# A four-layer graph network on one core: ScalarE's exponential ahead of its diagonal in the attention stage, and every eighth edge tile by product in the second and third edge phases

## The chip, the cores and the metric

The kernel runs on one core of a Trainium2 chip. The metric is the device time of one execution in microseconds, smaller is better. The names of the engines: TensorE (PE, and PEld for its weight loads), VectorE (DVE), ScalarE (ACT), GpSimd (POOL) and SyncE (SP), which only issues DMAs here.

## What is computed

3125 nodes with 64 features and 103125 edges, sorted by destination. Four layers follow each other, each with a residual and a layer norm. Cut to what matters here:

```python
def layer0(x, src, dst, edge_attr_16):          # attention over the edges
    h = (x @ W_node).reshape(n, H, HD)
    attn = a_src_node[src] + a_dst_node[dst] + edge_attr_16 @ W_edge
    attn = where(attn >= 0, attn, 0.2 * attn)
    attn_max = zeros((n, H)).at[dst].max(attn)
    attn = exp(attn - attn_max[dst])
    attn = attn / (zeros((n, H)).at[dst].add(attn)[dst] + 1e-8)
    out = zeros((n, H, HD)).at[dst].add(h[src] * attn[:, :, None])
    ...
def layer2(x, src, dst, edge_attr):             # three edge phases, l = 0, 1, 2
    for l in range(3):
        m = relu(concatenate([x[src], edge_attr]) @ msg_W[l] + msg_b[l])
        aggr = segment_sum(m, dst, n) * inv_cnt
        x = l2norm(relu(concatenate([aggr, x]) @ agg_W[l] + agg_b[l]))
        if l < 2:
            edge_attr = relu(concatenate([x[src], x[dst], edge_attr]) @ edge_W[l] + edge_b[l])
```

Layers 1 and 3 multiply node features with the adjacency counts, three times each.

## The kernel before, in words

The edges are cut into 202 tiles of 512 (128 partitions times J = 4). Since they are sorted by destination, one tile's destinations lie in a window of W = 20 nodes, and a tile's sums over destinations are products with a one-hot matrix of 128 x 20 that are added into an accumulator in SBUF at the window's base. The rows of the sources come by indirect DMA from a table in HBM: four gathers on GpSimd for each tile, one for each J.

Every stage over the edges is written as a software pipeline (`pipeline`, L39). Each engine has a list of steps with lags: in turn T it runs, in the order of the list, step s for tile T minus its lag. Tiles, buffers and semaphores go around a ring of R, and the body of R turns is a hardware loop. The order within a turn is thus written out by hand for each engine; between engines only semaphores count.

**Attention stage** (`attention_phase`, R = 10). VectorE's turn is add_counts, exponent, mask_maxima, attend, merge, take_maxima, reduce, weigh, build, add (L676 and L677). `exponent` (L656) writes the argument of the exponential; `reduce` (L631) takes the maxima of the masked scores over 512 columns; `weigh` (L661, L663) copies the exponentials and multiplies the rows by them. ScalarE's turn is take_index (L688), evacuate (L707, L710), stack_maxima (L716, the diagonal matrix of the maxima), exponential (L723, L725), source_rows (L696, L701). GpSimd gathers a tile's rows once `take_index` has copied its indices. TensorE turns tiles, computes scores, and in `turn` and `turn_masked` also has filler products (`stay_awake`, L740).

**Edge phases A, B and C** (`edge_phase`, for l = 0, 1, 2). A turns the edge features of a tile (two transposes on TensorE, L1594 and L1595, then ScalarE's copy, L1533), multiplies them with the message weights, adds the gathered rows, and scatters. B has in front of this the update of the edge features (L = 1: update, add_sources, relu_new, turn_new, evacuate_new), and its SP stores the turned new features of each tile into `features` (keep_features, L1358), 128 KB a tile. C loads them from there (`known`, L1352) and turns nothing but the one-hot.

A few tiles are not gathered but taken *by product*: the node features, split into three bf16 parts, stand in SBUF, and 100 matmuls with one-hot matrices of 128 x 512 (25 blocks of nodes, times 4) pick the rows (pick_mixed, L1694). VectorE makes each of the 25 one-hot blocks by comparing the sources, spread over the partitions by TensorE (sources_mixed, L1650), with the numbers of the nodes (compare_mixed, L1456), and collects the result (collect_mixed, L1465). TensorE turns it (turn_picked), ScalarE evacuates it (evacuate_picked), and the update and the message get one more product each (L1614, L1635). In B and C the program runs in TURNS = 12 turns over a ring of R = 6, the last of the twelve (`by_product`) is the tile by product, and the blocks of its one-hot are spread over BUSY = 8 turns, three or four in each, in three sets of tiles. So 16 of the 202 tiles go by product. GpSimd skips such a tile.

SP loads ahead of use: `load` waits until the tile R places before has been turned. In B it also brings the counts for layer 3 back into SBUF (load_counts), in 32 pieces.

## Time and profile before

| | us |
|---|---|
| median of 3 runs | 4752.5 (4752.48 to 4753.97) |
| profiled execution | 4746.36 |
| its span, first to last instruction | 4744.0 |
| mean granted TensorE clock | 0.875 |
| busy: TensorE | 3790.1 (80%) |
| busy: VectorE | 3080.0 (65%) |
| busy: GpSimd | 2869.5 (60%) |
| busy: ScalarE | 1784.3 (38%) |

The attention stage lies at about 107 to 1295 us of the span, phase A at 1560 to 2435, B at 2519 to 3460, C at 3547 to 4485; layers 1 and 3 stand between and behind. The span is the core's time between its first and last instruction, and the time of the execution is a few us more. Busy is the time in which an engine had an instruction running; a share over the whole span mixes stages with different limits.

### The profile page before, as it was taken

The page shows a single profiled execution, that of the slowest core. Times are in us where ns is not written, and L with a number is a line of the kernel's source. Part 1 is how long each engine was busy: PE and PEld are TensorE (multiplying, and loading weights), DVE is VectorE, ACT ScalarE, POOL GpSimd, SP SyncE. Part 2 cuts the span into 40 slices and gives each one's busy share as a digit, 9 for nine tenths or more (in the row PEclk, how much of TensorE's full clock was granted, in tenths as well). Part 3 has the DMA queues.
Part 4 walks back from the last instruction along what each step waited for, and adds up shares of the span by engine and source line. Part 5 has one row for each costly group of instructions (what it writes and reads, how often), then busy time and mean ns, then how long its engine had stood idle before and what let it go on. Part 6 is the DMA issues. An engine that isn't in the chain of part 4 may idle for free. (4 is left out here: it accounts for less than half of the span.)

```text
span 4744.0 us, 112637 instructions
## 1 busy us (share of the span) xinstructions
PE 3790.1 (80%) x31716; PEld 3277.2 (69%) x31716; DVE 3080.0 (65%) x9537; ACT 1784.3 (38%) x6130; POOL 2869.5 (60%) x3020
## 2 busy tenths in 40 slices
PE   2888888888768677777777888888878888888777
PEld 1666666666667566666656787888757887788667
DVE  5777777777765677777746655666445665556365
ACT  0555555555421445455313333333322333333220
POOL 0776666666400677777735777777717777777500
PEclk9898899999878899999967989898858888888779
DMA  1111111111100222222204444444423322323200
GB/s 30 35 32 30 30 30 30 30 30 30 25 1 4 65 70 70 71 71 71 70 23 131 126 127 123 123 127 125 122 65 88 87 85 85 86 84 87 61 1 9
DMA packets 372118, 307.17 MB, mean 65 GB/s; under 512 B 187487, under 2 KB 319563, under 8 KB 371933
## 3 DMA queue, kind: packets, MB, share of 16 engines
q0 software_dynamic: 95744, 148.65, 12.7%
q1 hardware_dynamic: 273154, 155.72, 11.5%
q8 instruction: 89, 1.46, 0.1%
q10 hardware_dynamic: 3034, 0.56, 0.1%
q14 instruction: 97, 0.79, 0.1%
HBM read 256.37 MB, written 48.27 MB: 64 GB/s over the span
## 5 line engine op out<-in xcount | busy, mean ns | idle before, releaser
L575 POOL DMA_INDIRECT s_rows<-table,s_index x808 | 790.1, 978 | 361.6 <-issue 292.8
L1076 PE MATMUL ps_p<-parts,adj 128*128 128x192 bf16 (+1 forms) x3750 | 333.9, 249 | 67.1 <-DVE parts L1154 64.4
L1076 PEld LDWEIGHTS ps_p<-parts,adj 128*128 128x128 fp8e4 x3750 | 320.9, 118 | 80.0 <-issue 40.9
L696 ACT ACTIVATE s_away<-iota_p,src_neg 128x128 f16<-128x128 f16 x808 | 257.8, 389 | 0.7
L758 PE MATMUL ps_counts<-s_ohkey,s_ohsrc 128*128 128x500 f16 x808 | 217.0, 393 | 50.4 <-issue 49.9
L604 DVE TENSOR_SCALAR s_ohkey<-iota_key,s_key 128x500 f16<-128x500 f16 x808 | 228.9, 344 | 0.0
L740 PE MATMUL ps_turned<-iota_key,iota_p 128*128 128x256 f16 x1212 | 195.1, 305 | 37.5 <-PEq L134 37.5
L716 ACT ACTIVATE s_mdiag<-stack_id,s_mcol 80x20 f32<-80x20 f32 x202 | 62.8, 311 | 424.0 <-DVE s_mcol L631 424.0
L1396 POOL DMA_INDIRECT e_rows0C<-table_c,e_index0C x136 | 129.0, 948 | 81.0 <-ACT e_index3C L1517 40.8
L740 PEld LDWEIGHTS ps_turned<-iota_key,iota_p 128*128 128x128 f16 x1212 | 132.6, 110 | 61.5 <-issue 37.6
L625 DVE TENSOR_TENSOR adj<-adj,ps_counts 128x500 f32 x202 | 134.5, 666 | 54.6 <-issue 52.5
L799 PEld LDWEIGHTS ps_sums<-s_oh,s_msg 128*69 128x69 f32 x1616 | 135.6, 156 | 34.6 <-DVE acc L671 27.1
L1396 POOL DMA_INDIRECT e_rows0B<-src_table,e_index0B x136 | 130.0, 956 | 41.9 <-issue 38.7
L1396 POOL DMA_INDIRECT e_rows3C<-table_c,e_index3C x136 | 129.6, 953 | 41.4 <-issue 39.3
L1396 POOL DMA_INDIRECT e_rows2B<-src_table,e_index2B x136 | 129.4, 951 | 41.4 <-issue 40.5
L1396 POOL DMA_INDIRECT e_rows2C<-table_c,e_index2C x136 | 129.2, 950 | 41.4 <-issue 41.1
L1396 POOL DMA_INDIRECT e_rows1B<-src_table,e_index1B x136 | 129.0, 948 | 41.4 <-issue 38.1
L1396 POOL DMA_INDIRECT e_rows3B<-src_table,e_index3B x136 | 128.6, 946 | 41.4 <-issue 40.5
L1396 POOL DMA_INDIRECT e_rows1C<-table_c,e_index1C x136 | 128.6, 945 | 41.4 <-issue 38.4
L1396 POOL DMA_INDIRECT e_rows4B<-src_table,e_index4B x132 | 125.6, 952 | 40.2 <-issue 37.5
L1396 POOL DMA_INDIRECT e_rows4C<-table_c,e_index4C x132 | 124.8, 945 | 40.2 <-issue 38.1
L799 PE MATMUL ps_sums<-s_oh,s_msg 128*69 128x20 f32 x1616 | 143.6, 225 | 4.2 <-DVE acc L671 1.3
(974 smaller groups left out, 13192.0 us busy)
## 6 DMA issues: line engine op xcount, KB each, us to landing
s_rows<-table,s_index POOLq DMA_INDIRECT x808
adj<-turned_counts SPq DMA_DIRECT2D x32, 312.5 KB
s_ea<-in_edge_attr_dram SPq DMA_DIRECT2D x201, 32.0 KB
e_ea0B<-in_edge_attr_dram SPq DMA_DIRECT2D x34, 128.0 KB
e_ea1B<-in_edge_attr_dram SPq DMA_DIRECT2D x34, 128.0 KB
e_ea2B<-in_edge_attr_dram SPq DMA_DIRECT2D x34, 128.0 KB
features<-e_featT_0B SPq DMA_DIRECT2D x34, 128.0 KB, 1.9
features<-e_featT_1B SPq DMA_DIRECT2D x34, 128.0 KB
```

The costliest lines, as they stand in the source:

```text
L575: pool.indirect_dma_start(rows[q][:, j, :], None, table0, bass.IndirectOffsetOnAxis(ap=index[q][:, j:j + 1], axis=0)).then_inc(rows_in[q], 16)
L604: ins = dve.tensor_scalar(ohkey[q][j][:, :], G.iota_key[:, :], key[:, bass.ds(t, 1), j], None, ALU.is_equal)
L625: dve.tensor_tensor(window, window, ps_a[:, 0:S.NB * W], ALU.add).then_inc(adj_ok, 1)
L696: ins = act.activation(away[q][:, j, :], G.iota_p[:, :], ACT.Abs, bias=G.src_neg[:, bass.ds(t, 1), j])
L716: act.activation(mdiag[q][:, :], G.stack_id[0:H * W, :], ACT.Identity, scale=mcol[q][:, 0:1]).then_inc(mdiag_ok, 1)
L740: pe.matmul(out, G.iota_p[:, :], G.iota_key[:, 0:columns], start=True, stop=True)
L758: ins = pe.matmul(ps_a[:, 0:S.NB * W], ohsrc[q][:, j, :], ohkey[q][j][:, :], start=(j == 0), stop=(j == J - 1))
L799: ins = pe.matmul(ps_w[0:C0 + 1, 0:W], msg[q][:, j, :], oh[q][:, j, :], start=(j == 0), stop=(j == J - 1))
L1076: ins = pe.matmul(ps[n % NPS][:, 0:n_cols], weights[:, b, m * P:(m + 1) * P], parts[(k - 1) % 2][:, b, 0:n_cols], start=(b == 0), stop=(b ...
L1396: pool.indirect_dma_start(rows[q][:, j, :], None, table, bass.IndirectOffsetOnAxis(ap=index[q][:, j:j + 1], axis=0)).then_inc(rows_in[q], 16)
```

## The change

In the attention stage ScalarE's list of steps has the exponential in front of the diagonal, and all its lags but that of the index are one larger. That is all there.

In the edge phases: B and C run in 8 turns over a ring of 8, the last by product, with five blocks of one-hot in each of BUSY = 5 turns and two sets of tiles for them; three of the eight `winbd` buffers lie in a tile that is idle meanwhile (`G.y`). The collecting reduction is at the end of VectorE's turn and no longer at its head. Phase A stores its turned edge features tile by tile (`features0`), and B loads them turned, as C did before. The counts come back in 25 pieces. 25 tiles of 202 go by product in B and C, 177 are gathered.

```diff
-                pipeline(act, S.T, [(0, take_index), (3, evacuate), (5, stack_maxima), (9, exponential), (2, source_rows)], R)
+                pipeline(act, S.T, [(0, take_index), (4, evacuate), (10, exponential), (6, stack_maxima), (3, source_rows)], R)
...
-        R = 7 if counts else 6
-        TURNS = 2 * R if mixed else R
+        R = 7 if counts else 8 if mixed else 6
+        TURNS = R
...
+        in_idle = lambda q: idle[0:JW, (3 + q) * C:(4 + q) * C].rearrange("p (j c) -> p j c", j=J)
+        winbd = per_level(lambda k: ring(lambda q: in_idle(q) if mixed and q < 3 else sb(f"e_winbd{k}_{q}", [JW, J, D], F32)))
...
-            LAST, BUSY = TURNS - 1, 8
+            LAST, BUSY = TURNS - 1, 5
...
-            hot = [sb(f"e_hot{b}", [P, J, P], BF16) for b in range(3 * PER)]
+            hot = [sb(f"e_hot{b}", [P, J, P], BF16) for b in range(2 * PER)]
...
-                    place[b] = hot[(turn_number % 3) * PER + k]
+                    place[b] = hot[(turn_number % 2) * PER + k]
             compared = lambda q, i: BUSY * i + q
+            COLLECT, TURN = BUSY, BUSY + 1
...
-            PIECES = TURNS // R
-            CHUNKS = (S.T - 1) // R - 1
+            CHUNKS = (S.T - 1) // R
...
-                pipeline(sp, S.T, [(0, load)] + ([(R - 1, keep_features)] if keep is not None else []) +
+                pipeline(sp, S.T, [(0, load)] + ([(R - 1 if L else 4, keep_features)] if keep is not None else []) +
...
-                    if not (isinstance(i, int) and compared(q, i) < 3):
-                        dve.wait_ge(picked, compared(q, i) - 2)
+                    if q == 0 and later(t, TURNS):
+                        dve.wait_ge(picked, compared(0, i))
+                    elif q > 1:
+                        dve.wait_ge(picked, compared(q, i) - 1)
...
-                    if q == BUSY + 1 and not absent(t, q):
+                    if q == COLLECT and not absent(t, q):
...
-                pipeline(dve, S.T, ([(message_at // 2, collect)] if parts is not None else []) + ([(0, collect_mixed)] if mixed else []) +
+                pipeline(dve, S.T, ([(message_at // 2, collect)] if parts is not None else []) + [] +
                          halves([(sources_at[k], add_sources(k)) for k in range(L)] + [(message_at, add_message), (1, build), (add_at, add)]) +
-                         ([(0, compare)] if parts is not None else []) + ([(0, compare_mixed)] if mixed else []), TURNS, windows, stop)
+                         ([(0, compare)] if parts is not None else []) + ([(0, compare_mixed), (0, collect_mixed)] if mixed else []), TURNS, windows, stop)
...
+                        if keep is not None and L == 0 and later(t, R):
+                            act.wait_ge(kept[q], 16 * i)
+                            act.sem_inc(keeping, 1)
                         act.copy(featT[0][q][:, :], ps_t[:, 0:C]).then_inc(featT_ok[0], 1)
...
-    features = nc.dram_tensor("features", (S.T * P, J * D), F32, kind="Internal").ap()
+    features = [nc.dram_tensor(f"features{l}", (S.T * P, J * D), F32, kind="Internal").ap() for l in (0, 1)]
...
-                                edge_phase(nc, S, G, "AB"[l], src_table[l], dst_table[l], [wt["edge0"]][:l], wt[f"msg{l}"], edge_attr_64,
-                                       keep=features if l else None, counts=None if l else (adj_by_block, turned_dram),
+                                edge_phase(nc, S, G, "AB"[l], src_table[l], dst_table[l], [wt["edge0"]][:l], wt[f"msg{l}"], None if l else edge_attr_64,
+                                       known=features[0] if l else None, keep=features[l], counts=None if l else (adj_by_block, turned_dram),
```

The first place is ScalarE in the loop of the attention stage, from the index copy of one turn on (`s_index`), first before and then with the change. L716 is the diagonal, L723 and L725 are the exponential.

```order
L688 COPY s_index<-src_i 128x4
L706 REGISTER_ALU
L707 COPY s_ohT<-ps_turned 80x128
L710 COPY s_eaT<-ps_turned 64x128
L716 ACTIVATE s_mdiag<-stack_id,s_mcol 80x20
L723 ACTIVATE s_arg<-s_arg 128x16
L725 ACTIVATE s_msg<-s_arg 128x4x4
```

```order
L688 COPY s_index<-src_i 128x4
L706 REGISTER_ALU
L707 COPY s_ohT<-ps_turned 80x128
L710 COPY s_eaT<-ps_turned 64x128
L723 ACTIVATE s_arg<-s_arg 128x16
L725 ACTIVATE s_msg<-s_arg 128x4x4
L716 ACTIVATE s_mdiag<-stack_id,s_mcol 80x20
```

The exponential's two instructions now stand in front of the diagonal, and no instruction came or went.

The second place is VectorE in the loop of phase C, one turn in which it compares, before and with the change (`e_hot` are the one-hot blocks, `ps_srcC` the spread sources).

```order
L1423 TENSOR_TENSOR e_new0_1C<-ps_u0C,e_rows4C 128x256
L1479 TENSOR_TENSOR e_msg0C<-ps_mC,e_rows3C 128x256
L485 TENSOR_TENSOR e_oh0C<-rel,window 128x80
L1411 TENSOR_TENSOR e_winbd0_0C<-e_win0C,blockmask 80x256
L1487 ISA
L1487 TENSOR_TENSOR acc<-acc,ps_wC 64x20
L1456 TENSOR_SCALAR e_hot0C<-ps_srcC,node_number 128x512
L1456 TENSOR_SCALAR e_hot1C<-ps_srcC,node_number 128x512
L1456 TENSOR_SCALAR e_hot2C<-ps_srcC,node_number 128x512
```

```order
L1426 TENSOR_TENSOR e_new0_2C<-ps_u0C,e_rows2C 128x256
L1484 TENSOR_TENSOR e_msg1C<-ps_mC,e_rows1C 128x256
L485 TENSOR_TENSOR e_oh4C<-rel,window 128x80
L1414 TENSOR_TENSOR e_winbd0_4C<-e_win4C,blockmask 80x256
L1492 ISA
L1492 TENSOR_TENSOR acc<-acc,ps_wC 64x20
L1461 TENSOR_SCALAR e_hot0C<-ps_srcC,node_number 128x512
L1461 TENSOR_SCALAR e_hot1C<-ps_srcC,node_number 128x512
L1461 TENSOR_SCALAR e_hot2C<-ps_srcC,node_number 128x512
L1461 TENSOR_SCALAR e_hot3C<-ps_srcC,node_number 128x512
L1461 TENSOR_SCALAR e_hot4C<-ps_srcC,node_number 128x512
```

Five comparisons stand behind the same six instructions in place of three, and there are such turns five times in eight and not eight times in twelve.

The third place is TensorE in phase B, before and with the change, behind the picks of a turn (`ps_tB` is what is turned, `e_eaB` the edge features, `e_ohB` the one-hot).

```order
L1592 MATMUL ps_tB<-ident,e_oh1B 80x128
L1594 MATMUL ps_tB<-ident,e_ea1B 128x128
L1595 MATMUL ps_tB<-ident,e_ea1B 128x128
L1633 MATMUL ps_mB<-weights,e_featT1_5B 128x128
L1635 MATMUL ps_mB<-y 128x128
```

```order
L1593 MATMUL ps_tB<-ident,e_oh2B 80x128
L1641 MATMUL ps_mB<-weights,e_featT1_0B 128x128 x2
L1617 MATMUL ps_u0B<-y,e_ohT2B 128x128
L1618 MATMUL ps_u0B<-weights,e_featT0_2B 128x128
L1617 MATMUL ps_u0B<-y,e_ohT2B 128x128
```

The two transposes of the edge features are gone; `y` in L1617 is the window buffer that lies in the idle tile.

## Rows read from the trace of the kernel before

**Rows 1.** Busy time by stage: us, then busy of PE, PEld, DVE, ACT, POOL, clock, DMA share
```profile
400.00:1200.00 800.00, 675.45 (x4982) 518.56 (x4981) 614.15 (x2626) 415.17 (x1520) 531.49 (x553) 0.91 0.15 30
...
2620.00:3380.00 760.00, 655.14 (x5771) 611.64 (x5770) 462.51 (x1199) 279.16 (x1024) 575.49 (x606) 0.91 0.43 126
3640.00:4400.00 760.00, 650.64 (x5446) 600.43 (x5446) 461.14 (x1199) 238.77 (x858) 575.06 (x608) 0.86 0.30 86
```

**Rows 2.** Waits, attention stage, 400 to 1200 us: engine, tile, line, releaser: us, times, longest
```profile
DVE ps_vector L661 <- ACT s_msg L725: 98.2, 123, 0.8
```

**Rows 3.** Timeline of all engines, attention stage: start, length, instruction, [idle before, releaser]
```profile
601.88 0.16 DVE L656 TENSOR_TENSOR s_arg<-ps_spread,s_rows 128x16 f32<-128x16 f32 x1
...
603.40 0.67 DVE L631 TENSOR_REDUCE s_mcol<-ps_masked 80x1 f32<-80x512 f32 x1
604.17 0.31 ACT L716 ACTIVATE s_mdiag<-stack_id,s_mcol 80x20 f32<-80x20 f32 x1 [2.30 <-DVE s_mcol L631]
...
604.87 0.18 DVE L661 COPY ps_vector<-s_msg 128x16 f32<-128x16 f32 x1 [0.80 <-ACT s_msg L725]
```

**Rows 4.** Timeline of DVE, 20 tiles apart at the same place of the pattern
```profile
571.96 0.18 DVE L661 COPY ps_vector<-s_msg 128x16 f32<-128x16 f32 x1 [0.80 <-ACT s_msg L725]
...
687.98 0.18 DVE L661 COPY ps_vector<-s_msg 128x16 f32<-128x16 f32 x1 [0.80 <-ACT s_msg L725]
```

**Rows 5.** Timeline of POOL, nine gathers of the attention stage, first and last
```profile
607.37 0.94 POOL L575 DMA_INDIRECT s_rows<-table,s_index  x1 [0.30 <-issue]
...
617.36 0.94 POOL L575 DMA_INDIRECT s_rows<-table,s_index  x1 [0.30 <-issue]
```

**Rows 6.** Timeline of PE, the same instruction of three successive turns, attention stage
```profile
599.14 0.20 PE L785 MATMUL ps_maxima<-s_mdiag,blockmask 80*4 80x20 f32 x2 [0.89 <-ACT s_mdiag L716]
...
604.63 0.20 PE L785 MATMUL ps_maxima<-s_mdiag,blockmask 80*4 80x20 f32 x2 [0.89 <-ACT s_mdiag L716]
...
610.48 0.21 PE L785 MATMUL ps_maxima<-s_mdiag,blockmask 80*4 80x20 f32 x2
```

**Rows 7.** Windows of PE alone: busy, count, granted clock, DMA share, GB/s
```profile
605.00:608.40 3.40, 3.40 (x16) 0.51 0.10 21
3671.00:3689.00 18.00, 18.00 (x187) 1.00 0.33 96
```

**Rows 8.** Waits of DVE, phase C, 3640 to 4400 us
```profile
DVE e_new_1C L1423 <- DMA e_rows4C<-table_c,e_index4C: 57.2, 16, 4.1
DVE e_new_0C L1423 <- DMA e_rows3C<-table_c,e_index3C: 53.2, 17, 3.8
DVE e_new_2C L1423 <- DMA e_rows2C<-table_c,e_index2C: 47.6, 14, 3.7
...
DVE e_new_2C L1423 <- DMA e_rows5C<-table_c,e_index5C: 13.4, 12, 1.8
DVE e_new_0C L1423 <- DMA e_rows0C<-table_c,e_index0C: 12.5, 13, 1.1
```

**Rows 9.** Timeline of DVE, phase C, a turn with comparisons
```profile
3824.67 0.42 DVE L1423 TENSOR_TENSOR e_new_1C<-ps_u0C,e_rows4C 128x256 f32<-128x256 f32 x1 [3.88 <-DMA e_rows4C<-table_c,e_index4C]
...
3825.92 0.74 DVE L1456 TENSOR_SCALAR e_hot0C<-ps_srcC,node_number 128x512 bf16<-128x512 f32 x1
...
3827.24 0.73 DVE L1456 TENSOR_SCALAR e_hot2C<-ps_srcC,node_number 128x512 bf16<-128x512 f32 x1
```

**Rows 10.** Timeline of PE, phase C: one turn with three blocks, from L1609 to the next L1609
```profile
3675.48 0.49 PE L1609 MATMUL ps_u0C<-e_winbd_2C,e_ohT2C 80*128 80x128 f32 x2
...
3676.69 0.33 PE L1694 MATMUL ps_g0C<-node_partsC,e_hot8C 128*128 128x192 bf16 x2
...
3677.68 0.27 PE L1585 MATMUL ps_tC<-ident,e_oh3C 128*80 128x128 f32 x1
...
3678.90 0.49 PE L1609 MATMUL ps_u0C<-e_winbd_3C,e_ohT3C 80*128 80x128 f32 x2
```

**Rows 11.** The page's DMA issues: KB each, median us to landing
```profile
features<-e_featT_0B SPq DMA_DIRECT2D x34, 128.0 KB, 1.9
```

More of the change, by code:

```diff
@@ L1254, in three @@
         def three(f):
+            if TURNS % 4 == 0:
+                return [f(q) for q in range(4)] * (TURNS // 4)
             made = [f(q) for q in range(3 + TURNS % 3)]
@@ L1266, in edge_phase @@
         win = ring(lambda q: sb(f"e_win{q}", [JW, L * D], F32)) if L else None
-        winbd = per_level(lambda k: ring(lambda q: sb(f"e_winbd{k}_{q}", [JW, J, D], F32)))
+        idle = G.y[:, :, :].rearrange("p b c -> p (b c)")
+        in_idle = lambda q: idle[0:JW, (3 + q) * C:(4 + q) * C].rearrange("p (j c) -> p j c", j=J)
+        winbd = per_level(lambda k: ring(lambda q: in_idle(q) if mixed and q < 3 else sb(f"e_winbd{k}_{q}", [JW, J, D], F32)))
         new = per_level(lambda k: three(lambda q: sb(f"e_new{k}_{q}", [P, J, D], F32)))
@@ L1283, in edge_phase @@
             mixed_parts, w_spread, w_bias = mixed
-            LAST, BUSY = TURNS - 1, 8
+            LAST, BUSY = TURNS - 1, 5
             cuts = [(S.NB * k) // BUSY for k in range(BUSY + 1)]
             PER = max(cuts[k + 1] - cuts[k] for k in range(BUSY))
-            hot = [sb(f"e_hot{b}", [P, J, P], BF16) for b in range(3 * PER)]
+            hot = [sb(f"e_hot{b}", [P, J, P], BF16) for b in range(2 * PER)]
             ps_src, ps_g = pb("ps_src"), [pb(f"ps_g{k}") for k in (0, 1)]
             src_now = sb("e_src_now", [P, J], F32)
-            idle = G.y[:, :, :].rearrange("p b c -> p (b c)")
             picked_x, picked_xT = idle[:, 0:C].rearrange("p (j c) -> p j c", j=J), idle[:, C:2 * C]
@@ L1325, in edge_phase @@
         kept = each_turn(lambda q: sem(f"e_kept{q}_")) if keep is not None else None
+        keeping = sem("e_keeping_")
         def before(sems, q, i, amount):
@@ L1366, in load_counts @@
                 def load_counts(t, q, i):
-                    piece = i * PIECES + q // R
-                    if q % R == 0 and not (isinstance(piece, int) and piece >= CHUNKS):
+                    if q == 0 and not (isinstance(i, int) and i >= CHUNKS):
                         n = S.NB * S.NP // CHUNKS
-                        sp.dma_start(reload[1][:, bass.ds(piece * n, n)], reload[0][:, bass.ds(piece * n, n)]).then_inc(reloaded, 16)
-                pipeline(sp, S.T, [(0, load)] + ([(R - 1, keep_features)] if keep is not None else []) +
+                        sp.dma_start(reload[1][:, bass.ds(i * n, n)], reload[0][:, bass.ds(i * n, n)]).then_inc(reloaded, 16)
+                pipeline(sp, S.T, [(0, load)] + ([(R - 1 if L else 4, keep_features)] if keep is not None else []) +
                          ([(6, store_counts)] if counts else []) + ([(R, load_counts)] if reload else []), TURNS, stop=stop)
@@ L1512, in take_index @@
                         return
-                    if later(t, R):
+                    if later(t, R) and not by_product(q):
                         taken, amount = before(rows_in, q, i, 16 * J)
@@ L1698, in turn_picked @@
                 def turn_picked(t, q, i):
-                    if q == BUSY + 2 and not absent(t, q):
+                    if q == TURN and not absent(t, q):
                         pe.wait_ge(collected, i + 1)
@@ L1921, in gnn_program @@
                                 edge_phase(nc, S, G, "C", table_c, target_table_c, [wt["edge1"]], wt["msg2"], None,
-                                           known=features, mixed=mixed)
+                                           known=features[1], mixed=mixed)
                             nc.end_ifs()
```

## The prediction, made before the changed kernel ran

> **What bounds the kernel now.** I read the stage table first (busy time and granted clock of four stretches, one inside each long stage), then who waited for whom in the attention stage, then single rows in order of time.
>
> In the attention stage no engine is full: of 800 us VectorE is busy 614, TensorE 675 and GpSimd 531 [rows 1]. So a loop of waits sets the pace, and one wait dominates on VectorE: it stood 98.2 us, 123 times, for ScalarE's exponential [rows 2]. The rows of one tile show why [rows 3]. VectorE writes the exponential's argument at 601.88, and ScalarE is free from 601.87 (604.17 less its 2.30 of idling). But ScalarE's next instruction in its order is the diagonal, which waits for VectorE's reduction of 603.40; it starts at 604.17, the exponential comes behind it, and VectorE, done with the reduction at 604.07, starts its copy of the weights only at 604.87, after 0.80 us of idling for the exponential. VectorE waits for itself through ScalarE, once a tile. Copies at the same place of the pattern are 116.02 us apart, and 20 tiles lie between [rows 4]: 5.80 us a tile. A plain tile takes 5.49 us (599.14 to 604.63) [rows 6]; the rest is what the loop of 10 tiles costs at its edges.
>
> In the edge phases B and C GpSimd is the bound. It is busy 575 of 760 us in both [rows 1], yet it has no pause: where it has work, its gathers start 1.25 us apart, 0.94 busy and 0.30 of step (nine starts from 607.37 to 617.36, seven of them between the rows shown) [rows 5]. Four gathers make a tile: 5.0 us. At that pitch an engine that never pauses is busy 0.94 of 1.25, 75%, and 575 of 760 us is 76%: GpSimd doesn't pause in B and C. For the 186 tiles that are gathered it needs 930 us. VectorE stands waiting for such rows, 57.2, 53.2, 47.6, 13.4 and 12.5 us in 760 us of C [rows 8].
>
> **The change, part by part.** *Exponential ahead of the diagonal.* No instruction is added. The argument is there at 602.04 and ScalarE is free; diagonal and exponential together took 0.70 (604.17 to 604.87) [rows 3], so the exponential alone is over by 602.8, more than 1.2 us before VectorE wants it; the wait of 0.80 goes in each tile: 20 times 0.80 off 116.02 leaves 100.0, or 5.0 us a tile, 4.69 in a plain one. Behind the exponential stands the diagonal, which waits for a reduction that comes later anyway, so it loses nothing. The index copy moves one tile further ahead, which gives GpSimd one more tile of lead and costs nothing.
>
> What is late next? GpSimd's floor is 4 times 1.25, also 5.0. TensorE has 5.49 less 0.89 of waiting for the diagonal, 4.6 at most, at full clock. At half clock it took 5.85 from 604.63 to 610.48, with no wait before the latter [rows 6]; the clock of 605.0 to 608.4 was 0.51, the 1.2 GHz level [rows 7]. The stage's mean clock is 0.91 [rows 1], so 18% of the time is at the lower level, 3.6 of 20 tiles. Each now costs up to 5.85 less 4.69, 1.16 us; buffers between the engines hold some of it, and I take 0.8: 3 us in 20 tiles. That gives 103, 5.15 us a tile. Over 202 tiles the gain is 202 times (5.80 less 5.15): **131 us**. Bounds: 162 us with nothing lost to the clock or GpSimd; 61 us if the tile stops at 5.5.
>
> Could VectorE's work itself hold GpSimd up? In this stage the gathers run beside VectorE's four f16 comparisons of each tile (L604), and the nine from 607.37 on, almost two tiles long, kept 1.25 us [rows 5]. The Trainium skill, "SBUF — State Buffer", section "SBUF: two separate sides", says that a VectorE instruction in a two-port mode holds GpSimd off for its whole length; by that rule a denser VectorE would push the gathers apart and the stage would gain nothing. The trace doesn't agree for these gathers.
>
> *Every eighth tile by product in B and C.* Products go from 16 to 25 of 202 tiles, gathered tiles from 186 to 177. Nine tiles of 5.0 are 45 us off GpSimd in each phase. The other side is that 25 comparisons now fall in 8 turns and not in 12. In turns of 12 GpSimd needed 11 times 5.0, 55.0 us; in turns of 8 it needs 35.0, against 36.7 for 8 tiles before. VectorE in 55.0 us of C: busy 461.14/760 of it, 33.4 [rows 1]; waiting for rows 183.9/760 of it, 13.3 [rows 8]; the other 8.3 is waiting for TensorE and short gaps. Four plain turns less are 4 times 1.25, from the add of 3824.67 to the first comparison of 3825.92 [rows 9]. So VectorE keeps 28.4 busy, and with all 8.3 of the waiting 36.7: exactly the pace before, no gain. That is the upper bound of the cycle. The lower is GpSimd's 35.0. Those waits should shrink: a turn with five comparisons takes 1.25 and five times 0.66 (3825.92 to 3827.24 are two) [rows 9], 4.6 us, and TensorE at full clock took 3.42 for a turn with three blocks, 0.99 of it for the blocks (3676.69 to 3677.68) [rows 10]; with two more it is 4.1. So it is ahead of VectorE in the busy turns while its clock is full, and it idles less than before. I take 35.5, nearer to GpSimd, for both phases: 1.2 times 25 groups, **30 us each**, 60 in all. Bounds: 0 and 45 each; below 0 in the last rival.
>
> The comparison's wait is now for the turn two before, with two sets of tiles for the three, and the collecting reduction stands behind the last comparison. Queued behind either are the next turn's adds; TensorE and GpSimd wait for those, but GpSimd has four tiles of index lead, some 20 us, so one late turn costs nothing.
>
> *Stored turned features.* B no longer turns its edge rows: two transposes and one ScalarE copy fewer a tile, on engines that aren't the bound. I count 0, covered by the gathers; were TensorE the bound, it would be a gain. Phase A sends 128 KB a tile more from SP. The same store took 1.9 us to land in B [rows 11], and ScalarE waits for it only seven tiles later, 35 us. SP's next loads stand behind it, five tiles ahead of use. 0 us; bounds 0 and plus 5.
>
> **Sum.** 131, 30 and 30 off the profiled execution's 4746.4 us (span 4744.0) give 4555. The runs shown have a median of 4752.5, 6 us above; against it the forecast is **4561 us**. A measurement of this kernel tells about 0.2% from no change, 9.5 us.
>
> **Rivals.** *Everything hidden comes free.* GpSimd paces all three stages at 5.0 us a tile: 162 and twice 45, 4500 us. For it: the pitch holds wherever GpSimd has work [rows 1, 5]. Against: 5.0 is VectorE's limit too, and two equal limits seldom reach either. 16%.
>
> *The edge phases gain nothing.* VectorE keeps all its waiting and the group of eight stays at 36.7: 4752.5 less 131, 4621 us. For it: the sum above is a tie; C's clock was 0.86 [rows 1]. Against: TensorE's idle time shrinks. 17%.
>
> *The attention stage stops at 5.5.* TensorE at half clock, whose transposes stand ahead of ScalarE's evacuation and so of the exponential, holds VectorE. 61 and 60 off: 4631 us. For it: the 5.85 us turn [rows 6]; against: only a fifth of the tiles run at that clock. 9%. If denser comparisons pushed the gathers apart after all, the tile would stay at 5.80: 4692 us, 2%.
>
> *Slower: TensorE's clock in the edge phases.* A group of eight has, at full clock, 8 turns of 2.43 (3.42 less 0.99), 25 blocks of 0.33 and, as an estimate, 2 us for the product's own transposes and matmuls: 29.7. At the lower level it is twice that, 59. If TensorE ran low for half of that work, the group would take 44.6, and 50 groups times 7.9 are 395 us, 4752.5 less 131 plus 395: 5017 us. It decides the sign from a group of 39.3 us, a third of the work at the lower level. For it: C already has the lower level for 28% of its time [rows 1]. Against: from 3671 to 3689 TensorE was busy 18.00 of 18 us and kept 1.00 [rows 7], and the change makes the stretches without pause longer. 4%. The Trainium skill, "TensorE: Matmul & The Clock Gate", section "What's actually happening", has the clock low by default and released by activity; by it the denser phase would keep the higher level, and the trace so far agrees.
>
> **How the numbers follow.** The forecast has 50%, the rivals 16, 17, 9, 2 and 4, and 2 are left for no change at all. Faster: 94%; same: 2%; slower: 4%. The range runs from 4495, just below the free rival, to 4640, past the next two, and leaves out the 4692 case, the slower one and the tails.
>
> **What would show it.** Right: the wait of VectorE for the exponential gone and 20 tiles of attention in 101 to 105 us, the stage near 1060 us; gathers in B and C from first to last in some 895 us, with waits for rows down to 1 or 2 us a group. Wrong in the first part: the 0.80 comes back before another instruction of VectorE, or the wait for the index returns on GpSimd. Wrong in the second: gaps on GpSimd before gathers (it waits for an index or a message), VectorE waiting at the collecting reduction or for messages, and a granted clock below 0.86 in C. Phase A longer than 870 us would mean that the stores aren't free.

## The result, and the profile after

The changed kernel takes 4549.0 us (median of 4 runs, 4546.95 to 4559.76), against 4753.2 us before on the same chip: a ratio of 0.9575, 95% interval 0.9558 to 0.9591. Forecast were 4561 us. The profiled execution took 4549.42 us, its span is 4547.6.

The stages of the changed kernel, in windows: us, then busy time of PE, PEld, DVE, ACT and POOL, granted clock, DMA share and GB/s. They answer to [rows 1].

```profile
400.00:1000.00 600.00, 532.69 (x4260) 426.44 (x4258) 525.78 (x2249) 349.32 (x1302) 454.00 (x480) 0.94 0.18 35
...
2400.00:3160.00 760.00, 675.84 (x6444) 630.61 (x6445) 593.71 (x1433) 247.98 (x897) 577.70 (x599) 0.96 0.44 128
3400.00:4160.00 760.00, 676.71 (x6475) 631.10 (x6473) 592.97 (x1433) 248.46 (x898) 578.07 (x598) 0.96 0.30 86
```

In the attention stage GpSimd issued 480 gathers in 600 us, one every 1.25 us: it doesn't pause any more. TensorE's clock rose in all three stages. In B and C VectorE is 78% busy, where it was 61%.

The waits of VectorE and of GpSimd in the attention stage after the change, 400 to 1000 us (engine, tile, line, releaser: us, times, longest), answer to [rows 2].

```profile
DVE adj L625 <- issue: 33.0, 12, 4.4
DVE s_mrep L645 <- DVE maxima L638: 19.6, 118, 0.2
DVE ps_vector L661 <- ACT s_msg L725: 9.1, 14, 1.2
...
POOL s_rows L575 <- issue: 128.0, 420, 0.3
POOL s_rows L575 <- DVE s_msg L663: 16.8, 55, 0.3
```

The wait for the exponential is down from 98.2 us in 800 to 9.1 in 600. GpSimd's idle times are all 0.3, its step between two gathers. One tile of the stage, in the timeline of VectorE and ScalarE, answers to [rows 3].

```profile
602.21 0.16 DVE L656 TENSOR_TENSOR s_arg<-ps_spread,s_rows 128x16 f32<-128x16 f32 x1
...
603.73 0.67 DVE L631 TENSOR_REDUCE s_mcol<-ps_masked 80x1 f32<-80x512 f32 x1
604.33 0.15 DVE L661 COPY ps_vector<-s_msg 128x16 f32<-128x16 f32 x1
...
603.00 0.22 ACT L723 ACTIVATE s_arg<-s_arg 128x16 f32<-128x16 f32 x1
603.25 0.22 ACT L725 ACTIVATE s_msg<-s_arg 128x16 f32<-128x16 f32 x1
604.50 0.31 ACT L716 ACTIVATE s_mdiag<-stack_id,s_mcol 80x20 f32<-80x20 f32 x1 [1.03 <-DVE s_mcol L631]
```

The exponential ends at 603.47, while VectorE is still at other work, and VectorE's copy (L661) starts at 604.33, as the reduction ends, without a wait. The diagonal comes after it. Copies 20 tiles apart, at the place of the pattern behind the step from one body of ten turns to the next, answer to [rows 4]: 100.79 us, 5.04 a tile.

```profile
571.52 0.16 DVE L661 COPY ps_vector<-s_msg 128x16 f32<-128x16 f32 x1
...
672.31 0.16 DVE L661 COPY ps_vector<-s_msg 128x16 f32<-128x16 f32 x1
```

Where the time went is read most easily from the first and last gather of each stage, in the timeline of POOL. All times are us.

| | attention | A | B | C |
|---|---|---|---|---|
| before | 109.1 to 1258.9, 1149.8 | 1560.7 to 2429.9, 869.2 | 2519.7 to 3451.9, 932.2 | 3547.3 to 4478.3, 931.0 |
| changed | 108.9 to 1127.4, 1018.5 | 1420.1 to 2299.5, 879.4 | 2389.9 to 3288.2, 898.3 | 3383.3 to 4282.5, 899.1 |

So the attention stage's gathers gained 131.3 us, and what follows it started 140.6 us earlier: the drain behind the last gather is 9.3 shorter, as VectorE no longer trails GpSimd by as much (its last multiplication of rows, L663, stands at 1151.35, 24 us behind the last gather; before it was 33). A lost 10.2 us. B gained 33.9 and C 31.9. The rest is the same within 1 us. The spans differ by 196.4 us, the medians by 204.2: the profiled execution of before (4746.36) lay 7 us below its median, this one at its own.

VectorE's longest waits in B after the change, 2400 to 3160 us, answer to [rows 8], which are C's; C's are within 2 us of these.

```profile
DVE y L1470 <- PE ps_g1B L1702: 51.9, 21, 4.0
DVE e_new_2B L1426 <- DMA e_rows6B<-src_table,e_index6B: 43.0, 17, 4.3
...
DVE e_new_1B L1426 <- DMA e_rows5B<-src_table,e_index5B: 14.3, 9, 1.9
```

The first is the collecting reduction of the product, which waits for TensorE's picks, 2.4 us a group of eight; the others are waits for rows.

### The profile page after: what moved, and what is told of

Read it like the earlier page. It is cut to its first block and busy times, and to the rows that moved or that the text cites. A ratio compares the mean times of both kernels' runs of the same rounds, so it can differ in the third digit from the quotient of the medians.

```text
span 4547.6 us, 118014 instructions
## 1 busy us (share of the span) xinstructions
PE 3718.7 (82%) x33436; PEld 3266.1 (72%) x33436; DVE 3371.4 (74%) x10023; ACT 1731.6 (38%) x5964; POOL 2808.4 (62%) x2947
## 3 DMA queue, kind: packets, MB, share of 16 engines
q0 software_dynamic: 93440, 143.92, 12.7%
## 5 line engine op out<-in xcount | busy, mean ns | idle before, releaser
L604 DVE TENSOR_SCALAR s_ohkey<-iota_key,s_key 128x500 f16<-128x500 f16 x808 | 243.3, 362 | 0.0
L740 PE MATMUL ps_turned<-iota_key,iota_p 128*128 128x256 f16 x1212 | 178.3, 287 | 37.4 <-PEq L134 37.4
L716 ACT ACTIVATE s_mdiag<-stack_id,s_mcol 80x20 f32<-80x20 f32 x202 | 62.6, 310 | 212.6 <-DVE s_mcol L631 211.1
L1399 POOL DMA_INDIRECT e_rows0B<-src_table,e_index0B x104 | 99.8, 960 | 70.5 <-ACT e_index3B L1522 39.1
L1399 POOL DMA_INDIRECT e_rows0C<-table_c,e_index0C x104 | 98.9, 951 | 71.0 <-ACT e_index3C L1522 39.6
L758 PEld LDWEIGHTS ps_counts<-s_ohkey,s_ohsrc 128*128 128x128 f16 x808 | 72.5, 107 | 93.4 <-issue 50.5
L631 DVE TENSOR_REDUCE s_mcol<-ps_masked 80x1 f32<-80x512 f32 x202 | 136.0, 673 | 0.6 <-PE ps_masked L776 0.4
L1399 POOL DMA_INDIRECT e_rows0A<-src_table,e_index0A x116 | 109.5, 944 | 42.6 <-issue 32.5
L701 ACT ACTIVATE s_ohsrc<-s_away 128x512 f16<-128x512 f16 x202 | 127.2, 630 | 16.9
L1399 POOL DMA_INDIRECT e_rows3A<-src_table,e_index3A x116 | 110.0, 949 | 37.6 <-issue 31.4
L1399 POOL DMA_INDIRECT e_rows4A<-src_table,e_index4A x116 | 109.6, 945 | 36.4 <-issue 35.8
L1399 POOL DMA_INDIRECT e_rows2A<-src_table,e_index2A x116 | 109.9, 948 | 35.3 <-issue 33.2
```

The source lines that it names most:

```text
L604: ins = dve.tensor_scalar(ohkey[q][j][:, :], G.iota_key[:, :], key[:, bass.ds(t, 1), j], None, ALU.is_equal)
L631: dve.reduce_max(mcol[q][:, :], ps_m[0:H * W, :], axis=AX.X).then_inc(mcol_ok, 1)
L701: act.activation(ohsrc[q][:, :, :], away[q][:, :, :], ACT.Relu, bias=1.0, scale=-1.0).then_inc(src_ok, 1)
L716: act.activation(mdiag[q][:, :], G.stack_id[0:H * W, :], ACT.Identity, scale=mcol[q][:, 0:1]).then_inc(mdiag_ok, 1)
L740: pe.matmul(out, G.iota_p[:, :], G.iota_key[:, 0:columns], start=True, stop=True)
L758: ins = pe.matmul(ps_a[:, 0:S.NB * W], ohsrc[q][:, j, :], ohkey[q][j][:, :], start=(j == 0), stop=(j == J - 1))
```

## The experiments

Each kernel was timed beside the kernel before, on the same chip. In the diffs only the lines that matter are shown.

**1 to 4. Which half brings what, and which part of the attention stage's edit.** The first three put only the attention stage's order into the kernel before: the whole line, only the order, only the lags. The fourth is the changed kernel with the old line.

```diff
 kernel before: [(0, take_index), (3, evacuate), (5, stack_maxima), (9, exponential), (2, source_rows)]
+e1_attention:  [(0, take_index), (4, evacuate), (10, exponential), (6, stack_maxima), (3, source_rows)]
+e2_swap:       [(0, take_index), (3, evacuate), (9, exponential), (5, stack_maxima), (2, source_rows)]
+e3_lag:        [(0, take_index), (4, evacuate), (6, stack_maxima), (10, exponential), (3, source_rows)]
```

> The kernel before with ScalarE's new order of the attention stage alone (exponential ahead of the diagonal, and the index copy one tile further ahead). If the two halves of the change add up, it takes the stage's 131 to 141 us: 4612 to 4622 us. If the attention stage gains only together with something of the edge phases, it is above 4640.

> The kernel before with the exponential put ahead of the diagonal and nothing else: the index copy stays where it was. Theory (VectorE waited for itself through the diagonal, the index costs nothing): 4610 to 4630 us, and VectorE's wait of 98 us for the exponential gone. Rival (GpSimd's tile of lead is half of the gain): 4680 us or more, with pauses of GpSimd for an index.

> The kernel before with the index copy one tile further ahead of the rest and the diagonal still ahead of the exponential. Theory: 4753 us within 10, VectorE's wait for the exponential near 98 us. Rival (the lead on the index is what counts): below 4700.

> The changed kernel with the attention stage's order of before: only the edge phases are changed. From the gathers of the changed kernel (A plus 10 us, B minus 34, C minus 32): 4753 less 56, 4697 us, 4685 to 4705. Rival (part of what the whole change gave beyond the attention stage's own 131 us came from there too): 4680.

Measured: e1 4606.7 us, ratio 0.9702 (0.9686 to 0.9718), 146 below before by the medians and 142 by the ratio; e2 4613.8, 0.9713 (0.9697 to 0.9729), 139 below; e3 4751.4, 0.9995 (0.9986 to 1.0005), no difference; e4 4686.0, 0.9868 (0.9852 to 0.9885), 66 below by the medians and inside its range. VectorE's waits in the attention stage, 400 to 1200 us, first of e2 and then of e3:

```profile
DVE ps_vector L661 <- ACT s_msg L725: 13.1, 20, 1.2
```

```profile
DVE ps_vector L661 <- ACT s_msg L725: 111.0, 139, 0.8
```

The swap alone does it. The index copy one tile further ahead alone does nothing, as its theory had it, and nothing shows that it brings something on top of the swap, though e1 is 7 us below e2. In the profiles their attention stages are as long (gathers 1017.5 and 1017.8 us from first to last), and C's last gather stands at 4336.7 us in both. The 8 us between their spans (4602.7 and 4610.6) lie behind it: in e2 VectorE takes the last tile's rows 8.8 us after that gather, with a wait for TensorE ahead of it, in e1 after 3.2 us. The granted clock from 4300 to 4340 us, in the last part of C, was 0.50 in e2 and 0.63 in e1, and neither edit touches this part.

The two halves add up: by the ratios 3.0% and 1.3% are 4.3%, and the whole change brought 4.25%. The 146 us of e1 lie 5 above the range that was expected for it, which had the drain's 9 us in it. They are a difference of medians; between the profiled executions of e1 and of the kernel before it is 141.4 (4604.97 and 4746.36), as the stages give.

**5 and 6. What made A longer.** e5 puts only the stored features into the kernel before; e7 takes A's stores out of the changed kernel.

```diff
 e5_stored, on the kernel before:
-    ... edge_attr_64, keep=features if l else None, ...
+    ... None if l else edge_attr_64, known=features[0] if l else None, keep=features[l], ...
+                        if keep is not None and L == 0 and later(t, R):
+                            act.wait_ge(kept[q], 16 * i)
+                            act.sem_inc(keeping, 1)
                         act.copy(featT[0][q][:, :], ps_t[:, 0:C]).then_inc(featT_ok[0], 1)
 e7_no_store, on the changed kernel:
-    known=features[0] if l else None, keep=features[l],
+    known=edge_attr_64[0:S.TF * CH, :].rearrange("(r j) c -> r (j c)", j=J) if l else None, keep=features[1] if l else None,
```

> The kernel before with the stored turned features alone: phase A stores them, phase B loads them in place of the edge rows and turns nothing but the one-hot; ring, share of products and attention stage stay. Theory (GpSimd's gathers pace both phases, so the transposes that go were hidden): B within 3 us of its 932, and A 0 to 10 us longer than its 869, 4750 to 4763 us in all. Rival (the edge phases gained by the dropped transposes and copy): B shorter by 20 us or more, below 4735.

> The changed kernel without phase A's stores; phase B loads the same number of bytes from the edge rows themselves, unturned, so what it computes from them is other data. If the stores are what made A 10 us longer (879 against 869 from its first gather to its last): A 869, 4539 us. If it is TensorE's clock in that execution: A stays between 872 and 880, 4549 us within 4.

Measured: e5 4774.4 us, ratio 1.0043 (1.0029 to 1.0057), slower by more than its theory allowed; A 879.8, B 937.0, C 931.8 from first to last gather. e7 4542.8 us, 0.9567 (0.9544 to 0.9590); A 868.3, B 899.7, C 899.7. So the stored features alone cost 0.4%, 20 us, and A's part of it, 11 us, comes and goes with the stores. Of the rest the profile shows 5 us more in B, whose gathers became longer (51 over 1.0 us, where it was 20; their extra length alone is what B grew by, as in 10 to 12: 937.0 less 12.1 is 924.9, and before 932.2 less 7.4 is 924.8); the remainder it doesn't show, as its execution was the fastest of e5's five. The rival of e5, a gain by dropped transposes, fell: B had GpSimd for its bound and gained nothing. That leaves how the stores cost A 11 us, since they land in time. The timelines point to it. In the changed kernel, GpSimd pauses six times in A, three of them where a group of seven turns begins (in e5 six of seven). One of these, POOL first, then TensorE's transposes and ScalarE's copy of the same time:

```profile
2147.92 0.94 POOL L1399 DMA_INDIRECT e_rows5A<-src_table,e_index5A  x1 [0.30 <-issue]
2150.69 0.94 POOL L1399 DMA_INDIRECT e_rows0A<-src_table,e_index0A  x1 [1.83 <-ACT e_index0A L1522]
...
2147.14 0.27 PE L1603 MATMUL ps_tA<-ident,e_ea3A 128*128 128x128 f32 x1
2147.55 0.37 ACT L1541 COPY e_featT_3A<-ps_tA 128x256 f32<-128x256 f32 x1 [1.94 <-PE ps_tA L1603]
```

The transposes end at 2147.41, the copy starts at 2147.55, 0.14 later. Over 81 tiles (1900 to 2250 us) the median is 0.14 in the changed kernel (the expectation of e10 has 0.15, from rounded times), and 0.04 in the kernel before (82 tiles) and in e7 (83). Between the transposes' wait and the copy the change put the wait for the store and a semaphore increment. This link lies in a loop (TensorE turns, ScalarE copies, TensorE multiplies, and the index copy stands behind it on ScalarE), and my reading is that this loop was nearly as long as GpSimd's 30 us for a group; no run measured its length. Six of GpSimd's steps are over 1.6 us long in A, and what they have above 1.25 comes to 9 us; before, none was.

**7. The same wait, put first.**

```diff
 e10_wait_first, on the changed kernel, in evacuate:
+                    if known is None and keep is not None and L == 0 and later(t, R):
+                        act.wait_ge(kept[q], 16 * i)
+                        act.sem_inc(keeping, 1)
                     act.wait_ge(turned, t + 1)
...
-                        if keep is not None and L == 0 and later(t, R):
-                            act.wait_ge(kept[q], 16 * i)
-                            act.sem_inc(keeping, 1)
                         act.copy(featT[0][q][:, :], ps_t[:, 0:C]).then_inc(featT_ok[0], 1)
```

> The changed kernel with ScalarE's wait for phase A's store moved ahead of its wait for the transposes, so that nothing stands between the transposes' end and the copy. The store itself stays. In the changed kernel the copy starts 0.15 us after the transposes' end (median of 81), without the stores 0.04. If this link is what made A longer: the gap returns to 0.04, A to 868 to 870 us from first to last gather, 4540 us in all. If the stores' traffic on the DMA rings did it: A stays at 879 and the kernel at 4549.

Measured: A 870.4 us, 9 less than in the changed kernel, and no pause of GpSimd in it. The five other kernels here that have the stores with the wait in its old place (e4, e8, e9, e11, e12) took 874.9 to 882.1 in A, and e13 below, with the wait first, 868.6. Less what its gathers last above 0.94 us each, A takes 865.1 us before, 875.6 changed and 865.3 in e10. The median of the gap over 82 tiles is 0.04 again. In e10:

```profile
2101.30 0.27 PE L1603 MATMUL ps_tA<-ident,e_ea3A 128*128 128x128 f32 x1
...
2101.61 0.37 ACT L1541 COPY e_featT_3A<-ps_tA 128x256 f32<-128x256 f32 x1 [1.84 <-PE ps_tA L1603]
```

The stores and their traffic are all still there, so they weren't the cause; the place of the wait was. In all, e10 took 4544.8 us (4533.7 to 4558.0, 5 runs; ratio 0.9559, 0.9543 to 0.9576): the 9 us are seen in the stage, not beyond doubt in the whole, whose runs scatter as widely here.

**8. How near the next bound is in the attention stage.**

```diff
 e8_three, on the changed kernel:
-                    for j in range(J):
+                    for j in range(J - 1 if later(t, R) else J):
```

> The changed kernel with three gathers of source rows in place of four for each tile of the attention stage after the first ten (a quarter of its source rows is left out). If GpSimd alone paces the stage now at four times 1.25 us, the tile falls to what VectorE and TensorE need, 4.5 to 4.8 us: 40 to 100 us less, 4450 to 4510 us. If VectorE or TensorE is as late as GpSimd at 5.0 us: 4535 us or more.

Measured: 4533.4 us, ratio 0.9538 (0.9522 to 0.9554), 16 below the changed kernel; gathers from first to last 988.5 us, 4.9 a tile. The waits of GpSimd, 400 to 1000 us:

```profile
POOL s_rows L575 <- DVE s_msg L663: 131.1, 106, 5.5
```

GpSimd now waits for VectorE's multiplication of the rows. The second expectation (4535 us or more) missed by 2 us, the first by 23: with a quarter of GpSimd's work gone the tile fell only from 5.04 to 4.89, so VectorE's chain stands 0.15 us behind GpSimd's. The two limits are nearly one, and the stage would gain little from fewer gathers alone.

**9. One product more often.** Every seventh tile by product, with the comparisons in four turns of seven.

```diff
 e9_seventh, on the changed kernel:
-        R = 7 if counts else 8 if mixed else 6
+        R = 7 if counts else 7 if mixed else 6
-            LAST, BUSY = TURNS - 1, 5
+            LAST, BUSY = TURNS - 1, 4
```

> The changed kernel with every seventh tile by product in B and C in place of every eighth (28 of 202 tiles, rings of seven, the comparisons in four turns of the seven). Three fewer gathered tiles are 15 us less for GpSimd in each phase if it stays the bound: 4519 us, 4515 to 4530. If VectorE, with the same 25 comparisons in seven turns, becomes the bound: 4550 us or more, with pauses of GpSimd.

Measured: 4799.3 us, ratio 1.0084 (1.0067 to 1.0101), 250 slower than with every eighth; B 1020.7 and C 1027.2 us. First GpSimd's, then VectorE's longest wait in B, 2500 to 3260 us:

```profile
POOL e_rows0B L1402 <- ACT e_index0B L1525: 95.1, 21, 7.1
```

```profile
DVE y L1473 <- PE ps_g1B L1705: 77.3, 21, 4.7
```

Once in a group VectorE stands 3.7 us before the collecting reduction, where TensorE still picks, and what is queued behind it comes late, up to the index for which GpSimd stands 4.5 us. The pauses of the second expectation came, and cost far more than its 4550 us; but it had VectorE itself for the bound, and VectorE, busy 565 of 760 us, waits for TensorE. The bound moved to the chain of the product. Which of the edits, the shorter group or the denser turns, does it was not taken apart.

**10 to 12. What keeps B and C 14 and 15 us above GpSimd's floor.** 707 steps of 1.25 us are 884, measured are 898.3 and 899.1. GpSimd doesn't pause; some gathers are longer. Here is one in the timeline, POOL and VectorE of the changed kernel in B:

```profile
2738.01 0.94 POOL L1399 DMA_INDIRECT e_rows5B<-src_table,e_index5B  x1 [0.30 <-issue]
...
2739.24 0.41 DVE L1414 TENSOR_TENSOR e_winbd_5B<-e_win5B,blockmask 80x256 f32<-80x256 f32 x1
2739.26 1.21 POOL L1399 DMA_INDIRECT e_rows5B<-src_table,e_index5B  x1 [0.30 <-issue]
...
2740.77 0.94 POOL L1399 DMA_INDIRECT e_rows6B<-src_table,e_index6B  x1 [0.30 <-issue]
```

The gather of 2739.26 starts beside VectorE's multiplication of the window by the block mask, which ends at 2739.65, and lasts 1.21 in place of 0.94, to 2740.47, 0.82 behind that end. All 65 gathers of B that last over 1.0 us end 0.81 to 0.83 behind the end of such a multiplication. So the gather seems to stand still until VectorE is through. Two edits test this, the small multiplication and, for a control, fewer comparisons.

```diff
 e11_small_windows, on the changed kernel:
+                            c = 1 if later(t, 2 * R) else D
-                            ins = dve.tensor_tensor(winbd[k][q][:, :, :], ...
+                            ins = dve.tensor_tensor(winbd[k][q][:, :, 0:c], ...
 e12_fewer_compares, on the changed kernel:
-                    for b in range(cuts[q], cuts[q + 1]):
+                    for b in range(cuts[q], cuts[q + 1] - (1 if later(t, TURNS) else 0)):
```

> The changed kernel with VectorE's multiplication of the windows in B and C cut from 256 columns to 4 after the first sixteen tiles, so that most of the target's rows are left out of the update. Theory: this multiplication reads and writes SBUF alone, and a gather that starts beside it takes up to 0.31 us longer; in B and C 65 and 63 of 708 gathers lasted over 1.0 us, 17 us each. Without it: fewer than 25 of them in each, gathers from first to last 885 to 890 us where they took 898 and 899, 4525 to 4535 us. Rival (the long gathers have another cause): 898 and 4549 us.

> The control for it: the changed kernel with the last of the five comparisons of each busy turn left out in B and C, so that the products use old tiles there. It frees VectorE of 3.3 us in each group of eight, against 2.5 by the smaller multiplication, but the comparison reads PSUM. If VectorE's load were what delays GpSimd: B and C 890 us or less, below 4535. If only the operation from SBUF to SBUF counts: B and C between 894 and 900, 4540 to 4550 us.

Measured: e11 4525.3 us, ratio 0.9519 (0.9504 to 0.9533); 16 gathers over 1.0 us in each phase, B 887.0, C 887.3. e12 4536.9 us, 0.9543 (0.9529 to 0.9558); 27 and 51 such gathers, B 888.4, C 891.3. e11 kept to its expectation. The control did not: it shortened the phases nearly as much, on the side of its rival, by which VectorE's load delays GpSimd. But there too the gathers that are left over 1.0 us end behind the multiplication (26 of the 27 in B and all 51 in C), and fewer of them meet it, as it stands elsewhere against them when VectorE's turns have other work. What holds in each kernel is the sum. The time from first to last gather, less what the gathers last above 0.94 us each, summed from lengths in ns:

| | B | C |
|---|---|---|
| changed | 898.3 - 18.2 = 880.1 | 899.1 - 19.1 = 880.0 |
| e12 | 888.4 - 8.3 = 880.1 | 891.3 - 11.3 = 880.0 |
| e11 | 887.0 - 6.9 = 880.1 | 887.3 - 7.1 = 880.2 |

The lengthened gathers are the whole difference between these phases, whatever VectorE's load. The same sum explains the attention stage: 1018.5 less 14.0 is 1004.5 in the changed kernel, and e1 (1017.5 less 13.0), e12 (1025.1 less 20.6) and e13 (1021.2 less 16.7) come to 1004.5 as well. The time alone could not tell the multiplication from VectorE's load. The last kernel does: it leaves nothing out and gives ScalarE the multiplication, with more instructions than before.

```diff
 e13_scalar_windows, on e10, in B and C:
-                    if L:
+                    if L and not mixed:
...
+                def spread_windows(t, q, i):
+                    act.wait_ge(win_in[q], 16 * (i + 1))
+                    if later(t, R):
+                        act.wait_ge(updated[L - 1], t - R + 1)
+                    for j in range(J):
+                        ins = act.activation(winbd[0][q][:, j, :], win[q][:, 0:D], ACT.Identity, scale=G.blockmask[0:JW, j, 0:1])
+                    ins.then_inc(winbd_ok, 1)
...
+                         ([(2, spread_windows)] if mixed else []) + ([(4, widen_counts), (6, keep_counts)] if counts else []), TURNS, stop=stop)
```

> The run with the wait moved first, and beside it in B and C the multiplication of the windows taken from VectorE to ScalarE (four activations of 80 by 64 a tile, each scaled by the block mask's column; nothing is left out). If an operation of VectorE from SBUF to SBUF is what lengthens the gathers and one of ScalarE is not: gathers of B and C from first to last 885 to 890 us for 899 and 900, and 4515 to 4530 us in all. If ScalarE's own chain becomes late by it, or ScalarE's operation lengthens the gathers as well: 898 us or more, 4540 us or more.

Measured: 4508.2 us (4504.9 to 4516.5, 5 runs), ratio 0.9495, 95% interval 0.9482 to 0.9508. A 868.6, B 883.3, C 883.6 us, which is GpSimd's floor of 884, and less than expected in B, C and the whole. VectorE's load is not what did it: e13 leaves VectorE busy 547 us in 760 of B (2400 to 3160), e12 538, and yet e12 keeps 27 and 51 gathers over 1.0 us, e13 3 and 6. The gathers of three buffers in B, in groups by line (busy time, mean ns, idle time before them), first in the changed kernel and then in e13:

```profile
L1399 POOL DMA_INDIRECT e_rows4B<-src_table,e_index4B x100 | 98.3, 983 | 30.5 <-issue 29.6 <-ACT e_index6B L1522 0.9
L1399 POOL DMA_INDIRECT e_rows5B<-src_table,e_index5B x100 | 97.5, 975 | 30.5 <-issue 30.2 <-ACT e_index0B L1522 0.3
L1399 POOL DMA_INDIRECT e_rows3B<-src_table,e_index3B x100 | 97.4, 974 | 30.5 <-issue 30.2 <-ACT e_index5B L1522 0.3
```

```profile
L1399 POOL DMA_INDIRECT e_rows5B<-src_table,e_index5B x100 | 94.5, 945 | 30.5 <-issue 29.6 <-ACT e_index0B L1522 0.9
L1399 POOL DMA_INDIRECT e_rows4B<-src_table,e_index4B x100 | 94.5, 945 | 30.5 <-issue 26.8 <-ACT e_index6B L1522 2.7 <-DVE e_msg1B L1484 0.9
L1399 POOL DMA_INDIRECT e_rows3B<-src_table,e_index3B x100 | 94.4, 944 | 30.5 <-issue 28.4 <-ACT e_index5B L1522 0.9 <-ACT e_index6B L1522 0.6
```

The idle time before the gathers is the same to a tenth; only their length changed. By the ratios this version is 0.8% faster than the changed kernel, and the intervals don't meet. ScalarE's operation, four activations of 80 by 64 from SBUF to SBUF (busy 408 us of 760 in B, where it was 248), held no gather up: 133 gathers of B and 130 of C had one running within their first 0.3 us, and none lasted over 1.0.

## Why the prediction was right, and where it was not

**Exponential ahead of the diagonal: 131 us forecast, 131.3 measured** from first to last gather, 140.6 up to phase A. The mechanism is as forecast: the wait went, the order alone does it (e2), the index costs and brings nothing (e3). 20 tiles take 100.8 us, just below the 101 to 105 foretold. That the size came out to the microsecond is luck, made of two errors that cancel. Before, I took 5.80 us a tile from 20 tiles in the middle of the stage [rows 4], while the stage's mean is 5.69 (1149.8 over 202 tiles); after, I took 5.15, and it is 5.04. The second is the 3 us per 20 tiles that TensorE's half clock was to cost: the tile keeps to GpSimd's 5.0. The stage's granted clock rose from 0.91 to 0.94, and VectorE's waits from 400 to 1000 us have none for TensorE. The 0.04 us above 5.0 are lengthened gathers, as shown above. The exponential ended at 603.47, 1.1 us after its argument and not 0.7, as ScalarE evacuates first; it is still 0.86 ahead of the copy that wants it. Not forecast were the 9 us of the drain.

**Every eighth tile by product: 30 us each forecast, 33.9 and 31.9 measured.** The group takes 35.6 us (28 gathers at 1.271 us), forecast 35.5, and GpSimd stays the bound. But the half microsecond above 35.0 was put to VectorE's load and waits, and it is not that: it is lengthened gathers (e13 brought both phases to the floor with them gone). The waits for rows are 58.7 us in 760 of B (43.0, 14.3 and 1.4), 2.7 a group, above the 1 to 2 foretold and below the 8.9 of before (183.9 in 760, [rows 8], times 36.7). One of the signs that the prediction named for being wrong here did appear, VectorE waiting at the collecting reduction: 51.9 us in 760 of B, its longest wait, and 52.6 of C, where it was 29.3 and 34.9. It cost nothing, since GpSimd doesn't pause for it; in e9, where it is 3.7 us a group, GpSimd does. The clock is 0.96, not below 0.86: the rival of a slower TensorE clock had the wrong sign.

**Stored features: 0 forecast, bounds 0 and plus 5; measured plus 10 to 11 in A.** This step failed. I looked at the store's landing and at SP's queue, and passed over the wait as satisfied in time. It is; but to execute it, with its increment, took 0.10 us between the transposes and the copy, and put ahead of them (e10) it cost nothing. The text had named the sign to look for (A above 870 us), and A took 879.

**The index one tile earlier: 0**, and e3 agrees.

**The port.** The prediction weighed a rule of the Trainium skill against nine gathers of the attention stage, found them unmoved, and gave it 2% as a rival. Those nine are as it says, but they were too few to judge by: from 400 to 1200 us of the same stage, 90 of 552 gathers last over 1.0 us, up to 1.13, and each ends 0.81 to 0.83 us behind the end of one of the f16 comparisons (L604). So the stage as a whole fits the rule. It cost nothing before, when GpSimd had pauses to spare. With the change 32 gathers of the stage last over 1.0 us, 11.0 us above 0.94 in all, and 30 of them end 0.81 to 0.90 behind a VectorE operation from SBUF to SBUF, 28 of these the f16 comparison. That the denser turn meets the gathers less often was not foreseen, and the rival's 4692 us stayed away because of where the comparisons fell, not because the trace spoke against it.

Nor did the prediction ask where the edge phases' VectorE would hit. In B and C, before, 20 and 21 of 744 gathers lasted over 1.0 us, 3.8 and 3.0 us above 0.94 in all; with the change 65 and 63 of 708, 15.4 and 16.6 us. So the change brought some 12 us a phase of its own against it. The Trainium skill, "SBUF — State Buffer", section "SBUF: two separate sides", says also that a VectorE instruction with two inputs in SBUF, when it starts first, takes the shared port pair for its whole length from a GpSimd instruction that reads SBUF. By that rule, which the prediction did not cite, and with the gather as such an instruction (its indices stand in SBUF), the multiplication of two SBUF tensors lengthens gathers, and ScalarE's doesn't; the runs agree with both (65 gathers that end 0.81 to 0.83 us after its end; none by ScalarE's in e13, where 3 and 6 long ones are left beside the one-hot comparison, L485, which has two SBUF inputs too). They don't agree with the part on which starts first: 24 of the 65, and 32 of C's 63, began up to 0.23 us before the multiplication and were held all the same, while no such multiplication in B and C lasted over 0.47 us, whatever gather it met. Here the measurement decides.

**The sum.** Forecast 191.5 us below the median of before, measured 204. Of the 12.7 between, 7 are the distance of the profiled execution of before from its median, which the changed kernel's doesn't have; the terms give the rest: the drain 9 more, B and C 6 more, A 10 less. The rivals are excluded by the stages' own times: all free (4500; the floor of 1008 in attention was missed by 10, that of B and C by 14 and 15), edge phases gain nothing (33.9 and 31.9), attention stops at 5.5 or stays at 5.80 (5.04), slower TensorE (clock 0.96). The mechanism of the first holds all the same, and the forecast had put it aside: GpSimd paces all three stages, the attention stage too. Its price was too high, as from 1149.8 us down to the floor of 1008 there are 142 us to gain and not 162.

## What to carry to other kernels

In a hand-written order, a step that waits for another engine's later product must stand behind every step whose input is already there; swapping two entries of a list brought 139 us here. A wait that is always satisfied need not be free: here it cost 9 to 10 us of A behind the last real wait of its step, and nothing ahead of it, where the engine idles anyway. And where GpSimd's gathers set the pace, look at their own lengths, not only at their pauses: 65 gathers of 708 hid 15 us in "busy" time, and the cure was to give the VectorE operation between two SBUF tensors to a ScalarE with time to spare. And a rule that nine rows seem to contradict wants all the rows of the stage before it is set aside.

## What was not expected of the hardware

In B and C of the changed kernel, nearly every gather (indirect DMA, 0.94 us on GpSimd) that starts between 0.06 us before and 0.23 us after the start of VectorE's multiplication of two SBUF tensors of 80 by 256 f32 (0.41 us) takes over 1.0 us (123 of 127), and ends 0.81 to 0.83 us behind that multiplication's end; five that started up to 0.23 before it were too, and the longest of these took 1.46 us. Comparisons of 128 by 512 with PSUM as their input (0.73 us) did not do this: 336 gathers of each phase had one running 0.1 to 0.2 us after their start, and none lasted over 1.01. ScalarE's activations from SBUF to SBUF did not either. And a wait of ScalarE that was long satisfied, with a semaphore increment behind it, delayed the copy after it by 0.10 us (0.14 against 0.04, medians of 81 and 82 tiles). Which of the two takes that time was not measured.
